# Two-bit search steps with bf16 masks, and one product for each pair in the inversion

## The diff under test

In `choose`, a round sets two bits. VectorE forms three candidates and writes three 0/1 masks in bf16. TensorE sums each mask over partitions with eight matmuls of 64 columns, accumulated over groups of eight tiles, which leaves 8 experts by 8 columns for each candidate. VectorE reduces these, compares with the capacity and adds the digit. Some small tiles now lie in PSUM. In `invert`, the two products for a pair (one with the tile number, one with the place) become one of 160 columns, and ScalarE scales the narrower one-hot tile. In `attention`, two waits of `rate` come after a yield instead of before it, and a view is cut to the size it has.

```diff
@@ -359,7 +359,11 @@
         place = sb("place", [P, TOPK, TILES], I32)
         w = self.bank[:, 7, :].rearrange("p (e t) -> p e t", e=E)
         per = lambda n, d=F32: sb(n, [P, E], d)
-        cand, least, more, count, quota = per("cand", I32), per("least", I32), per("more", I32), per("count"), per("quota")
+        least, count, quota = per("least", I32), per("count"), per("quota")
+        cand, counts = sb("cand", [P, 3, E], I32), sb("counts", [P, 3, E])
+        hit = [sb(f"hit{k}", [P, E, TILES], BF16) for k in range(3)]
+        digit, found = (self.bank[:, 6, 32 * k:32 * k + 3 * E].rearrange("p (k e) -> p k e", k=3) for k in range(2))
+        digit, chosen = digit.bitcast(I32), self.bank[:, 6, 64:64 + E].bitcast(I32)
         flat = lambda t: t[:, :, :].rearrange("p e t -> p (e t)")
         te = lambda t: t[:, :, :].rearrange("p e t -> p t e")
         over_t = lambda t: t.unsqueeze(2).to_broadcast([P, E, TILES])
@@ -368,7 +372,7 @@
         A = lambda t: t[:, :, :]
         tt, ts = v.tensor_tensor, v.tensor_scalar
         done = self.own_dve.done
-        BITS = 30
+        ROUNDS, GROUP = 15, 8
         counted, summed, masked, ranked, rated, turned, kept_w = (
             self.sem("ch_" + n) for n in ("counted", "summed", "masked", "ranked", "rated", "w_turned", "w_kept"))
 
@@ -382,36 +386,46 @@
             nc.sync.dma_start(self.dram["xn"][0:N, D:WIDE].rearrange("(t p) e -> p t e", p=P), at_t[:, :, :], allow_slow_non_contiguous=True).then_inc(kept_w, 16)
 
         def pe():
-            for k in range(BITS + 1):
-                nc.tensor.wait_ge(counted, turn * (BITS + 1) + k + 1)
-                if k == BITS:
-                    nc.tensor.wait_ge(masked, 2 * turn + 1)
-                nc.tensor.matmul(bank[0][:, 0:E], c("ones"), count[:, :], start=True, stop=True).then_inc(summed, 1)
+            for r in range(ROUNDS):
+                for k in range(3):
+                    nc.tensor.wait_ge(counted, turn * (3 * ROUNDS + 1) + 3 * r + k + 1)
+                    for t in range(0, TILES, GROUP):
+                        m = nc.tensor.matmul(bank[0][:, k * E * GROUP:(k + 1) * E * GROUP], self.ones_b[:, :], hit[k][:, :, t:t + GROUP], start=t == 0, stop=t == TILES - GROUP)
+                m.then_inc(summed, 1)
+            nc.tensor.wait_ge(counted, (turn + 1) * (3 * ROUNDS + 1))
+            nc.tensor.wait_ge(masked, 2 * turn + 1)
+            nc.tensor.matmul(bank[0][:, 0:E], c("ones"), count[:, :], start=True, stop=True).then_inc(summed, 1)
             for k, mask in enumerate((above, equal)):
                 nc.tensor.wait_ge(masked, 2 * turn + k + 1)
                 nc.tensor.matmul(bank[1 + 2 * k], self.ones_b[:, :], flat(mask), start=True, stop=True)
                 nc.tensor.matmul(bank[2 + 2 * k], self.before_b[:, :], flat(mask), start=True, stop=True).then_inc(ranked, 1)
 
         def dve():
-            sums = turn * (BITS + 1)
+            sums = turn * (ROUNDS + 1)
             for _ in self.rate(turn, 1, rows, cols, A(p), A(a), small):
                 pass
             v.tensor_copy(A(w), A(self.dense))
+            for k in range(3):
+                v.memset(digit[:, k, :], (k + 1) << 2 * (ROUNDS - 1))
             v.memset(least[:, :], 0).then_inc(rated, 1)
             v.wait_ge(rated, turn + 1)
-            for k in range(BITS):
-                done(ts(cand[:, :], least[:, :], 1 << (BITS - 1 - k), None, ALU.bitwise_or))
-                done(tt(A(a), A(w), over_t(cand[:, :].bitcast(F32)), ALU.is_ge))
-                v.tensor_reduce(count[:, :], A(a), AX.X, ALU.add).then_inc(counted, 1)
-                v.wait_ge(summed, sums + k + 1)
-                done(ts(more[:, :], bank[0][:, 0:E], float(CAP), None, ALU.is_ge))
-                done(v.copy_predicated(least[:, :], more[:, :], cand[:, :]))
+            for r in range(ROUNDS):
+                done(tt(cand[:, :, :], digit, least[:, :].unsqueeze(1).to_broadcast([P, 3, E]), ALU.bitwise_or))
+                for k in range(3):
+                    tt(A(hit[k]), A(w), over_t(cand[:, k, :].bitcast(F32)), ALU.is_ge).then_inc(counted, 1)
+                ts(digit, digit, 2, None, ALU.logical_shift_right)
+                v.wait_ge(summed, sums + r + 1)
+                done(v.tensor_reduce(counts[:, :, :].rearrange("p k e -> p (k e)"), bank[0][:, 0:3 * E * GROUP].rearrange("p (x t) -> p x t", t=GROUP), AX.X, ALU.add))
+                done(ts(found, counts[:, :, :], float(CAP), float(1 << 2 * (ROUNDS - 1 - r)), ALU.is_ge, ALU.mult))
+                with nc.allow_low_precision(reason="sums of up to three times one power of two are exact"):
+                    done(v.tensor_reduce(chosen, found.rearrange("p k e -> p e k"), AX.X, ALU.add))
+                done(tt(least[:, :], chosen, least[:, :], ALU.bitwise_or))
             floor = over_t(least[:, :].bitcast(F32))
             tt(A(above), A(w), floor, ALU.is_gt).then_inc(masked, 1)
             v.wait_ge(masked, 2 * turn + 1)
             v.tensor_reduce(count[:, :], A(above), AX.X, ALU.add).then_inc(counted, 1)
             tt(A(equal), A(w), floor, ALU.is_equal).then_inc(masked, 1)
-            v.wait_ge(summed, sums + BITS + 1)
+            v.wait_ge(summed, sums + ROUNDS + 1)
             done(ts(quota[:, :], bank[0][:, 0:E], -1.0, float(CAP), ALU.mult, ALU.add))
 
             def before(k, out):
@@ -448,10 +462,9 @@
         whole = sb("whole", [P, TOPK, TILES], I32)
         lo, hi, tile_1 = sb("lo", [P, TOPK, TILES], BF16), sb("hi", [P, TOPK, TILES], BF16), sb("tile_1", [P, TILES], BF16)
         wide = sb("wide", [P, P, G], BF16)
-        is_lo, lo_at = ([sb(f"{n}{u}", [P, P, G], BF16) for u in range(2)] for n in ("is_lo", "lo_at"))
-        is_hi, hi_at = ([sb(f"{n}{u}", [P, COLS, G], BF16) for u in range(2)] for n in ("is_hi", "hi_at"))
+        is_lo, is_hi, at_hi = ([sb(f"{n}{u}", [P, w, G], BF16) for u in range(2)] for n, w in (("is_lo", P), ("is_hi", COLS), ("at_hi", 2 * COLS)))
         found, none = sb("found", [P, COLS]), sb("none", [P, COLS])
-        tables = [self.bank[:, 5, 0:COLS], self.bank[:, 6, 0:COLS]]
+        tables = [self.bank[:, 5, 0:COLS], self.bank[:, 5, COLS:2 * COLS]]
         done = self.own_dve.done
         wide_ready, hot_ready, at_ready, placed = (self.sem("in_" + n) for n in ("wide_ready", "hot_ready", "at_ready", "placed"))
         first = turn * STEPS
@@ -466,9 +479,10 @@
                 k, t0, u = n // (TILES // G), n % (TILES // G) * G, n % 2
                 over = lambda x, count: x.unsqueeze(1).to_broadcast([P, count, G])
                 need(v, placed, first + n - 1)
-                v.tensor_tensor(is_lo[u][:, :, :], wide[:, :, :], over(lo[:, k, t0:t0 + G], P), ALU.is_equal).then_inc(hot_ready, 1)
-                done(v.tensor_tensor(is_hi[u][:, :, :], wide[:, 0:COLS, :], over(hi[:, k, t0:t0 + G], COLS), ALU.is_equal))
-                v.tensor_tensor(hi_at[u][:, :, :], is_hi[u][:, :, :], over(tile_1[:, t0:t0 + G], COLS), ALU.mult).then_inc(hot_ready, 1)
+                v.tensor_tensor(is_hi[u][:, :, :], wide[:, 0:COLS, :], over(hi[:, k, t0:t0 + G], COLS), ALU.is_equal).then_inc(hot_ready, 1)
+                v.tensor_tensor(is_lo[u][:, :, :], wide[:, :, :], over(lo[:, k, t0:t0 + G], P), ALU.is_equal)
+                v.wait_ge(hot_ready, 2 * (first + n) + 1)
+                v.tensor_tensor(at_hi[u][:, 0:COLS, :], is_hi[u][:, :, :], over(tile_1[:, t0:t0 + G], COLS), ALU.mult).then_inc(hot_ready, 1)
             v.wait_ge(placed, first + STEPS)
             done(v.tensor_scalar(none[:, :], tables[0], 0.0, c("empty"), ALU.is_equal, ALU.mult))
             done(v.tensor_scalar(found[:, :], tables[0], float(P), -float(P + 1), ALU.mult, ALU.add))
@@ -479,17 +493,15 @@
             for n in range(STEPS):
                 nc.scalar.wait_ge(hot_ready, 2 * (first + n) + 1)
                 need(nc.scalar, placed, first + n - 1)
-                nc.scalar.activation(lo_at[n % 2][:, :, :], is_lo[n % 2][:, :, :], ACT.Copy, scale=c("place_1")).then_inc(at_ready, 1)
+                nc.scalar.activation(at_hi[n % 2][:, COLS:, :], is_hi[n % 2][:, :, :], ACT.Copy, scale=c("place_1")).then_inc(at_ready, 1)
 
         def pe():
             for n in range(STEPS):
                 u = n % 2
                 nc.tensor.wait_ge(hot_ready, 2 * (first + n) + 2)
-                for g in range(G):
-                    m = nc.tensor.matmul(tables[0], is_lo[u][:, :, g], hi_at[u][:, :, g], start=n == g == 0, stop=n == STEPS - 1 and g == G - 1, skip_group_check=True)
                 nc.tensor.wait_ge(at_ready, first + n + 1)
                 for g in range(G):
-                    m = nc.tensor.matmul(tables[1], lo_at[u][:, :, g], is_hi[u][:, :, g], start=n == g == 0, stop=n == STEPS - 1 and g == G - 1, skip_group_check=True)
+                    m = nc.tensor.matmul(self.bank[:, 5, 0:2 * COLS], is_lo[u][:, :, g], at_hi[u][:, :, g], start=n == g == 0, stop=n == STEPS - 1 and g == G - 1)
                 m.then_inc(placed, 1)
 
```

(4 more changed lines are left out.)

## What the kernel has to compute

```python
capacity = max(1, int(CF * N / E))            # 1280
topw, topi = jax.lax.top_k(probs, K)          # K = 2
topw = topw / (topw.sum(-1, keepdims=True) + 1e-06)
order = jnp.lexsort((-fw, fe))                # by expert, then by falling weight
se, sw, st = (fe[order], fw[order], ft[order])
rank = jnp.arange(N * K) - starts[se]
keep = rank < capacity
disp = jnp.zeros((E, capacity + 1, D), x.dtype).at[se, pos].set(xf[st])
```

## The kernel as it stood

| what | us |
|---|---|
| time, median of 3 runs (lowest, highest) | 3598.28 (3596.3, 3598.54) |
| the profiled execution | 3596.09 |
| its span | 3594.3 |
| TensorE busy | 3206.2 (89%) |
| VectorE busy | 2453.4 (68%) |
| search, turn 0: first L403 to first L410 | 92.9 |
| search, turn 1: the same | 92.1 |
| one undisturbed search step, L404 to the next L404 | 2.71 |
| L404, L405, L407, L408, L403 in it | 0.69, 0.69, 0.17, 0.17, 0.17 |
| inversion, turn 0: first L469 to first L473 | 42.3 |
| L469, L470, L471 in one of its steps | 1.23, 0.82, 0.83 |

### Its profile

The page is one execution under the profiler, slowest core; times in us unless marked ns, Lnnn a source line. Parts: engine busy times, 40 slices in busy tenths (PEclk is TensorE's granted clock), DMA queues, the critical chain, the costliest instruction groups (busy, mean ns, idle before and its releaser), DMA issues. The chain is left out here.

```text
span 3594.3 us, 92537 instructions
## 1 busy us (share of the span) xinstructions
PE 3206.2 (89%) x37956; PEld 2829.4 (79%) x37956; DVE 2453.4 (68%) x5225; ACT 1333.9 (37%) x2912; POOL 1653.6 (46%) x1800
## 2 busy tenths in 40 slices
PE   8159999999946999999999999999982599999998
PEld 8149999999923777777777777777772499999998
DVE  6765666666437878877878888877746666666664
ACT  2013333333322444454445444454440133333333
POOL 2205555555245555555555555554112055555552
PEclk9999999999966999999999999999995599999999
DMA  6502332222100000000000000000001023222221
GB/s 200 170 0 78 68 68 67 66 66 54 25 18 8 14 20 20 16 20 20 16 20 20 16 20 18 16 14 14 14 17 41 3 77 69 68 66 66 66 54 25
DMA packets 122626, 154.36 MB, mean 43 GB/s; under 512 B 27872, under 2 KB 108384, under 8 KB 122080
## 3 DMA queue, kind: packets, MB, share of 16 engines
q1 hardware_dynamic: 82608, 97.03, 8.6%
q0 software_dynamic: 30720, 42.62, 7.4%
q10 hardware_dynamic: 8880, 8.79, 0.7%
HBM read 101.34 MB, written 55.45 MB: 44 GB/s over the span
## 5 line engine op out<-in xcount | busy, mean ns | idle before, releaser
L666 DVE TENSOR_TENSOR act_low<-th,act 128x512 fp32r<-128x512 f32 x320 | 393.2, 1229 | 223.6 <-ACT act L643 223.6
L643 ACT ACTIVATE act<-th 128x512 fp32r<-128x512 f32 x320 | 202.4, 632 | 631.1 <-DVE th L663 631.1
L566 PE MATMUL bank<-dT,wg 128*128 128x256 f32 x1280 | 368.6, 288 | 3.0 <-DVE dT_low L650 3.0
L566 PE MATMUL bank<-wd,act 128*128 128x256 f32 x1280 | 360.5, 282 | 2.1 <-DVE act_low L666 1.8
L566 PE MATMUL bank<-dT_low,wg 128*128 128x256 f32 x1280 | 361.1, 282 | 0.0
L566 PE MATMUL bank<-dT,wu_low 128*128 128x256 f32 x1280 | 360.9, 282 | 0.0
L566 PE MATMUL bank<-dT,wg_low 128*128 128x256 f32 x1280 | 360.6, 282 | 0.0
L566 PE MATMUL bank<-dT_low,wu 128*128 128x256 f32 x1280 | 360.6, 282 | 0.0
L566 PE MATMUL bank<-wd_low,act 128*128 128x256 f32 x1280 | 360.4, 282 | 0.0
L566 PE MATMUL bank<-dT,wu 128*128 128x256 f32 x1280 | 360.1, 281 | 0.0
L566 PE MATMUL bank<-wd,act_low 128*128 128x256 f32 x1280 | 359.4, 281 | 0.0
(11 more groups left out here) (266 smaller groups left out, 8611.5 us busy)
## 6 DMA issues: line engine op xcount, KB each, us to landing
stage<-in_wg SPq DMA_DIRECT2D x16, 1024.0 KB, 4.9
stage<-in_wu SPq DMA_DIRECT2D x16, 1024.0 KB, 4.9
stage<-in_wd SPq DMA_DIRECT2D x16, 1024.0 KB, 5.0
x<-in_x SPq DMA_DIRECT2D x16, 512.0 KB, 5.4
tmp_xn<-xn ACTq DMA_DIRECT2D x16, 512.0 KB, 5.7
x<-tmp_x SPq DMA_DIRECT2D x64, 128.0 KB, 2.0
out<-x SPq DMA_DIRECT2D x64, 128.0 KB, 2.0
tmp_xn<-xn SPq DMA_DIRECT2D x64, 128.0 KB, 2.8
```

Of the source, the lines that this page charges most:

```text
L566: m = nc.tensor.matmul(out, left[x].bitcast(F32R), right[y].bitcast(F32R), start=first and n == 0, stop=last and n == 2)
L643: nc.scalar.activation(act_[par][0][:, 2 * r:2 * r + 2, :].rearrange("p f w -> p (f w)").bitcast(F32R), th[q][:, :], ACT.Copy).then_inc(ac ...
L666: v.tensor_tensor(rest.bitcast(F32R), th[q][:, :], lead, ALU.subtract).then_inc(act_ready, 1)
```

## On the chip

Change in run time: -1.9%.

The changed kernel takes 3530.11 us (median of 4 runs, 3529.06 to 3530.84), against 3598.15 us for the kernel before in the same comparison: 68.0 us less, ratio 0.9814 (95% interval 0.9802 to 0.9826). The profiled execution spans 3529.0 us, against 3594.3 us.

The account below looks back on a forecast made before the run. Search and inversion were taken to lie before a barrier the expert loop waits for, with TensorE setting the search round and binding the old inversion. Savings of 2 x (14 + 16) = 60 us gave 3539 us, range 3500 to 3566.

Parts of the forecast that it names:

- 14 us a turn in the search: Search in `choose`: fifteen rounds of about 5.2 us take 78 us against 92.5, saving about 14 us a turn.
- 16 us in the inversion: Inversion in `invert`: eight steps and a tail take about 26 us instead of 42.3, saving 16 us a turn.
- both stretches lie in full on the path: Search and inversion stand before a barrier the expert loop waits for, so their savings should leave the span, twice.
- the stalls would go: Search: VectorE stalls beside GpSimd's subtractions, about 11 us a turn, should go because every VectorE instruction has a PSUM operand.
- TensorE, and not the compares, sets a round of 5.2 us: Search round: TensorE's matmuls, not the compares (3 x 0.7 us), set the round, at about 5.2 us.
- The term of 24 small matmuls: Search round: 24 matmuls of 64 columns at 0.12 to 0.15 us each take 2.9 to 3.7 us.
- a round of 4 us: Search, if TensorE runs at its faster rate: a round falls to 4 us, 35 us more saved; no chance given.
- Sixteen matmuls of 160 columns should take 2.4 to 3 us: Inversion step: sixteen merged matmuls take 2.4 to 3 us, where 32 matmuls took 4.9 us.
- VectorE's three instructions, put at 2.75 us: Inversion step: VectorE's three instructions take 2.75 us and bind as much as the sixteen merged matmuls.
- 60 were forecast: Whole change: search and inversion savings over two turns, 2 x (14 + 16) = 60 us.
- the moved waits: Attention: the waits moved after a yield should be worth nothing.

## Looking back

### Why the prediction held, and where it was wrong

The prediction was 3539 us, 9 us above the measured 3530.11 us, from two nearly equal gains: 14 us a turn in the search and 16 us in the inversion. The first was more than twice as large (35.2 and 34.4 us), and the second was nearly absent (1.4 us). That the sum came so near is luck: one gain was 20 to 21 us too small a turn and the other 15 us too large.

**The main cause is the search for the thresholds.** It fell from 92.9 to 57.7 us in the first turn and from 92.1 to 57.7 us in the second. With the new search and the old inversion the kernel took 3529.85 us, the same as the whole change; with the new inversion and the old search it took 3592.69 us, against 3594.37 us for the kernel before in the same comparison. Of the 35.2 us of the first search, about 12 us are stalls that are gone, 13 us come from summing a mask on TensorE instead of VectorE, and 10 to 11 us from two bits sharing one chain of waits.

**Right: both stretches lie in full on the path.** The span shortened by 65.3 us where the two stretches shortened by 72.3 us. An inversion slowed by strided writes, from 40.9 to 62.3 us a turn, made the kernel 40 us slower, nearly twice those 21.4 us.

**Right: the stalls would go.** I took about 11 us a turn. With the small tiles put back into SBUF, and nothing else changed, the searches grew from 57.7 to 69.7 and 69.3 us. A comparison of 24 elements then lasted 3.38 us, up to the end of a GpSimd subtraction. The Trainium skill, SBUF — State Buffer, section Who interferes with whom, says that GpSimd and VectorE share one pair of SBUF ports, and that a VectorE instruction with at most one SBUF input, outside the modes that use two ports, doesn't contend for it. It counts `tensor_scalar` among those that can enter such a mode, lets two SBUF inputs contend with a GpSimd instruction that reads SBUF, and says that `tensor_reduce` never contends on trn2. The rows agree: copy_predicated with two SBUF inputs took 4.20 us beside a subtraction, and 1.83 us beside a cast, where it takes 0.17 us alone; the comparison, a `tensor_scalar` from SBUF to SBUF, took 3.38 us; a reduction from SBUF to SBUF kept its 0.69 us beside a subtraction of the kernel before; and with the tiles in PSUM nothing in the search took longer than its usual time.

**Wrong: that TensorE, and not the compares, sets a round of 5.2 us.** The term of 24 small matmuls was mis-sized. I took 0.12 to 0.15 us for 64 columns from matmuls of 80 columns that follow each other every 0.153 us. A round took 3.84 us; the weight loads of eight matmuls of 64 columns took 0.45 us, 0.056 us each, and kept pace with masks made every 0.6 us. VectorE waited only 0.6 us a round for them. Against the forecast round that is 1.4 us, or 20 us a turn, more saved. The forecast had also named a round of 4 us, if TensorE ran at its faster rate. The size came, but the next paragraphs show another reason for it.

**Wrong: "Sixteen matmuls of 160 columns should take 2.4 to 3 us".** In each of the inversion's eight steps they took 4.74 us, for 4.9 us before, so the inversion fell from 42.3 to 40.9 us and not to 26. I had read the 0.153 us of an 80-column matmul as a price of the instruction. It was a price of its moving columns, 1.9 ns each (0.153 / 80, and 0.298 / 160 after the change). Merging two products halves the instructions and leaves 2,560 columns a step. (VectorE's three instructions, put at 2.75 us, take 2.8 us in the kernel before, which changes nothing.)

**Both errors have one root: the distance of the moving columns in SBUF.** In the inversion, neighbouring columns lie 32 bytes apart. With the 160 columns side by side and everything else in TensorE's work the same, a matmul took 0.147 us instead of 0.298 us. With the weights side by side instead, it stayed at 0.299 us. The search's masks are read in runs of eight neighbouring bf16 values, 16 bytes, and at 0.056 us for 64 columns they pay 0.9 ns a column. The trace of the kernel before already had this price, behind its search, where matmuls of 512 neighbouring bf16 columns start every 0.43 us, 0.84 ns a column:

```profile
208.56 0.63 PE L393 MATMUL bank<-above,before_b 128*128 128x512 bf16 x1
208.99 0.63 PE L392 MATMUL bank<-equal,ones_b 128*128 128x512 bf16 x1
209.42 0.63 PE L393 MATMUL bank<-equal,before_b 128*128 128x512 bf16 x1
```

So the search's matmuls cost what columns that lie together cost elsewhere, and no row shows that a faster rate of TensorE had a part in it. For the inversion two runs show the root; for the search it rests on this comparison of prices, as no run moved the masks' columns apart. The Trainium skill, Advanced Engine Details and Errata, section Memory Cachelines, says that SBUF has lines of 16 bytes, that at least two accesses to one line are needed to hide its latency, and that a new line for each access costs a penalty. The rows agree, and give the penalty here as a factor of about two. That the lines are the reason is the page's account; no run tried a distance between 2 and 32 bytes.

**The rest of the sum.** The stretches gave 72.3 us in the trace, where 60 were forecast. Some 6 us of that are not in the span, because the experts and the attention between the turns took 2457.1 us instead of 2450.8 us. Six other kernels with the changed attention took 2452.6 to 2454.4 us there, whichever search or inversion they had. Within the attention, the time from its first to its last output tile was 1493.9 us before and 1498.1 us after, but 1493.6 us for the kernel with the new inversion alone, which has the moved waits as well. So the 6 us aren't the price of the moved waits, which were forecast at nothing. But all seven kernels that have them took about 2 us or more longer between the turns than the one profile without them, and no run moved them alone: whether they cost 2 us isn't shown. What makes this stretch vary stays open, and with it why the inversion's 1.4 us a turn don't appear in the time.

### What to carry to other kernels

Before matmuls are merged to save instructions, divide the measured time of one by its columns: if that is well above what the same engine takes for contiguous data, the columns or their layout are the price, and a merge that keeps their number saves nothing. Moving the stride to the engine that writes the tile can cost far more than TensorE gains. In this serial chain of tiny VectorE instructions beside GpSimd work, a PSUM operand in each of them kept the chain from stalling, and work done for three candidates at once shared the chain's waits.

### What the runs showed of the hardware that was not expected

Strided writes were very dear. A VectorE product of 1,280 bf16 elements took 0.82 us with a contiguous output and 5.78 us with neighbouring outputs 320 bytes apart; ScalarE's scaled copy of as many took 1.36 and 5.99 us. A comparison of 2,048 elements took 1.22 us, and 9.26 us with outputs 256 bytes apart. That is 4.5 to 4.7 ns an element in all three.

The granted clock was 1.00 in the first turn's search and inversion and 0.50 in the second's (2.4 and 1.2 GHz), and TensorE's busy time was the same: 27.07 and 27.05 us in the searches, 38.10 and 38.09 us in the inversions. In these sparse stretches the granted clock didn't tell how fast the matmuls went.
